# A graph layer with mixing and experts: the last pass written out, its bias row added in the first pass, and the mix placed ahead of the output product

**Profile.** How to read it: one execution, slowest core, us unless ns; L and a number is a source line. 1 busy time by engine, 2 the same in 40 slices (tenths; PEclk the granted TensorE clock), 3 DMA queues, 4 the chain that set the end, 5 groups by cost and what they waited for, 6 DMA issues and landing times. The chain is left out here.

```text
span 2767.1 us, 46813 instructions
## 1 busy us (share of the span) xinstructions
PE 2555.6 (92%) x13418; PEld 2131.2 (77%) x13418; DVE 1651.8 (60%) x3948; ACT 1067.0 (39%) x2080; POOL 1207.4 (44%) x1584
## 2 busy tenths in 40 slices
PE   5999999999999999959799976999786999999998
PEld 5888888888888888847588865888665777777776
DVE  4554545545455454436455654555556888888886
ACT  2233232332323223224344433444335555555553
POOL 2443344433434334327222273222466666665662
PEclk9999999999999999979899988999897999999999
DMA  5223221232212322156677765777555344444441
GB/s 141 60 60 96 75 67 59 59 101 69 67 59 62 101 71 63 45 136 102 201 237 239 226 133 130 240 238 237 155 93 151 112 132 129 126 124 135 123 123 53
DMA packets 147023, 334.19 MB, mean 121 GB/s; under 512 B 61815, under 2 KB 61879, under 8 KB 144191
## 3 DMA queue, kind: packets, MB, share of 16 engines
q1 hardware_dynamic: 107264, 302.24, 36.1%
q0 software_dynamic: 39680, 31.02, 6.4%
HBM read 153.69 MB, written 179.25 MB: 120 GB/s over the span
## 5 line engine op out<-in xcount | busy, mean ns | idle before, releaser
L558 DVE SCALAR_TENSOR_TENSOR a_ztl<-a_ring,a_zb,a_zth 128x500 fp32r<-128x500 f32 x160 | 116.5, 738 | 347.8 <-ACT a_zth L471 347.8
L87 PE MATMUL l_pp<-w_self_h,l_hth 128*125 128x512 f32 x640 | 267.2, 418 | 0.3 <-DVE l_htl L870 0.2
L89 PE MATMUL a_ring<-a_xth,a_w_lo 128*128 128x500 f32 x640 | 254.1, 397 | 0.0
L89 PE MATMUL l_pp<-w_self_h,l_htl 128*125 128x512 f32 x640 | 253.9, 397 | 0.0
L88 PE MATMUL l_pp<-w_self_l,l_hth 128*125 128x512 f32 x640 | 253.3, 396 | 0.0
L87 PE MATMUL a_ring<-a_xth,a_w_hi 128*128 128x500 f32 x640 | 249.3, 390 | 4.2 <-issue 4.2
L88 PE MATMUL a_ring<-a_xtl,a_w_hi 128*128 128x500 f32 x640 | 249.0, 389 | 0.0
L493 ACT ACTIVATE a_gz<-a_ring 125x256 f32<-125x256 f32 x320 | 122.2, 382 | 303.0 <-PE a_ring L89 302.8
L875 DVE TENSOR_TENSOR l_pout<-l_pp,bias 125x512 f32<-125x512 f32 x160 | 110.7, 692 | 214.1 <-PE l_pp L89 214.1
L887 ACT ACTIVATE l_h<-l_pin,l_rnorm 125x512 f32<-125x512 f32 x160 | 115.8, 723 | 263.7 <-POOL l_rnorm L850 263.7
L848 POOL TENSOR_SCALAR l_floor<-l_ss 125x1 f32<-125x1 f32 x160 | 38.4, 240 | 395.0 <-DVE l_junk L862 395.0
(11 more groups left out here) (234 smaller groups left out, 7537.2 us busy)
## 6 DMA issues: line engine op xcount, KB each, us to landing
l_pin<-kept_p SPq DMA_DIRECT2D x80, 448.0 KB
kept_h<-l_h SPq DMA_DIRECT2D x80, 448.0 KB
kept_p<-l_pout SPq DMA_DIRECT2D x80, 448.0 KB
a_x<-in_x SPq DMA_DIRECT2D x20, 896.0 KB
kept_h<-a_xn SPq DMA_DIRECT2D x40, 448.0 KB
kept_p<-a_pout SPq DMA_DIRECT2D x40, 448.0 KB
kept_phi_q<-a_phq SPq DMA_DIRECT2D x40, 448.0 KB
d_pin<-kept_p SPq DMA_DIRECT2D x40, 448.0 KB
```

Source lines behind the costliest of these rows:

```text
L87: pe.matmul(out, a_hi, b_hi, start=first, stop=False)
L89: return pe.matmul(out, a_lo, b_hi, start=False, stop=last)
L558: dve.scalar_tensor_tensor(zt[1][:, m, :], ring[m][:, 0:GT], zb[:, i, m:m + 1], zt[0][:, m, :].bitcast(F32), ALU.add, ALU.subtract).then_i ...
```

**Old kernel.**

| what | value |
|---|---|
| time, median of 3 runs | 2772.61 us (2770.97 to 2775.47) |
| the profiled execution: its own time, its span | 2769.31 us, 2767.1 us |
| TensorE busy, whole span | 2555.6 us (92%) |
| VectorE, ScalarE, GpSimd busy, whole span | 60%, 39%, 44% |
| first pass, 200 to 600 us: TensorE, VectorE, GpSimd busy | 399.19, 203.91, 165.89 us of 400; DMA share 0.24 |
| last pass, 2300 to 2600 us: TensorE, VectorE, GpSimd busy | 291.01, 257.97, 184.34 us of 300; DMA share 0.42 |
| granted TensorE clock in both of these stretches | 1.00 |

**Computes.**

```python
xn = _layernorm(x)
x = x + _gnn(xn, src, dst, W_self, W_neigh, b) + _mix(xn[None], Wq, bq, ..., Wp, bp, ...)[0]
x = x + _ffn(_layernorm(x)[None], Wg, W1, b1, W2, b2)[0]

def _mix(x, ...):
    q, k, v = split(x @ Wq + bq), split(x @ Wk + bk), split(x @ Wv + bv)
    phi_q, phi_k = sketch(gamma_q * q + beta_q), sketch(gamma_k * k + beta_k)
    out = (phi_q @ (phi_k.T @ v)) / (phi_q @ phi_k.sum(rows) + 1e-6)
    return out @ Wp + bp
```

**Patch.** The steps of the last pass are no longer looped. The first pass adds the bias bp to x (on GpSimd, after the normalization has read x), and stores x + bp to a new tensor `xb` in HBM; the next group's x is loaded when that store has landed. The last pass loads `xb` in place of x, has no bias matmul in the mix, and makes the mix ahead of the output product. Cut: the declarations, the waits' counts for one weight less, and the removed preparation of the bias rows in the last pass.

```diff
@@ first pass, SyncE
+            for l in range(3):
+                sp.dma_start(k.bias[:, l, :], arg["L0_gnn_b"][l:l + 1, :].partition_broadcast(P)).then_inc(rows_in, 16)
+            sp.dma_start(k.bp[:, :], arg["L0_mix_bp"]...).then_inc(rows_in, 16)
...
-            for l in range(3):
-                sp.dma_start(k.bias[:, l, :], arg["L0_gnn_b"][l:l + 1, :].partition_broadcast(P)).then_inc(rows_in, 16)
-            sp.dma_start(k.bp[:, :], arg["L0_mix_bp"]...).then_inc(rows_in, 16)
             def body(g):
+                sp.wait_ge(xb_done, J * (g + 1))
+                alone(sp, w.sp_waited)
+                for i in range(2):
+                    store_pair(sp, k.xb, x, g, 2 * i, xb_out)
                 sp.wait_ge(xn_done, J * (g + 1))
                 alone(sp, w.sp_waited)
-                if not is_last(g):
-                    load_group(sp, x, arg["x"], g + 1, x_in)
                 for i in range(2):
                     store_pair(sp, k.hs[0], xn, g, 2 * i, xn_out)
+                if not is_last(g):
+                    sp.wait_ge(xb_out, 64 * (g + 1))
+                    alone(sp, w.sp_waited)
+                    load_group(sp, x, arg["x"], g + 1, x_in)
@@ first pass, GpSimd
+            def add_row(g):
+                for j in range(J):
+                    pool.wait_ge(xn_done, J * g + j + 1)
+                    alone(pool, w.pool_waited)
+                    pool.tensor_tensor(x[:, j, :], x[:, j, :], k.bp[0:PT, :], ALU.add).then_inc(xb_done, 1)
             def body(g):
...
                     pool.tensor_tensor(k.kacc[:, :], k.kacc[:, :], phk[:, j % 2, :], ALU.add).then_inc(kacc_done, 1)
+                if not is_last(g):
+                    add_row(g + 1)
                 pool.wait_ge(edge_ready, 4 * (g + 1))
...
             rstds(0)
+            pool.wait_ge(rows_in, 64)
+            add_row(0)
             groups(pool, body)
@@ last pass
         def steps(eng, body):
-            tile_steps(eng, body, -6, NT + U, NT // U, per=U)
+            for s in range(-6, NT + U):
+                body(s, s % U)
@@ last pass, SyncE (also for the first loads)
-                    load_pair(sp, xin, arg["x"], group(n, jn) + 1, jn - 1, x_in[jn // 2])
+                    load_pair(sp, xin, k.xb, group(n, jn) + 1, jn - 1, x_in[jn // 2])
@@ last pass, TensorE: after the transposes to b_tq
+                if ok(s):
+                    pe.wait_ge(tq_lo, s + 1)
+                    need(pe, x2_done, s)
+                    for c in range(C):
+                        part = slice(c * PT, (c + 1) * PT)
+                        mm = three(pe, b_mix[0:PT, :], qt[0][:, j % 2, part], qt[1][:, j % 2, part], m_hi[:, c, :], m_lo[:, c, :], c == 0, c == C - 1)
+                    mm.then_inc(mix_full, 1)
                 n = s - U
                 if ok(n):
...
                     mm = pe.matmul(b_w2[0:PT, :], st[:, HC * PT:(HC + 1) * PT], w2[:, HC, :], start=False, stop=True)
                     mm.then_inc(out_full, 1)
-                if ok(s):
-                    pe.wait_ge(tq_lo, s + 1)
-                    need(pe, x2_done, s)
-                    pe.matmul(b_mix[0:PT, :], one[:, :], bp[:, :], start=True, stop=False)
-                    for c in range(C):
-                        part = slice(c * PT, (c + 1) * PT)
-                        mm = three(pe, b_mix[0:PT, :], qt[0][:, j % 2, part], qt[1][:, j % 2, part], m_hi[:, c, :], m_lo[:, c, :], False, c == C - 1)
-                    mm.then_inc(mix_full, 1)
```

More of the change, by code:

```diff
@@ L250, in build_pass_a @@
             "gz_done", "half_done", "phi_done", "ph_hi", "ph_lo", "kacc_done", "acc_done", "p1_done"))
-        xn_out = w.sem("xn_out")
+        xn_out, xb_done, xb_out = w.sem("xn_out"), w.sem("xb_done"), w.sem("xb_out")
         p_out = [w.sem(f"p_out{i}") for i in range(2)]
@@ L306, in _ @@
                                      arg[f"L0_mix_{z}G{m + 1}"]).then_inc(g_in, 16)
+            for l in range(3):
+                sp.dma_start(k.bias[:, l, :], arg["L0_gnn_b"][l:l + 1, :].partition_broadcast(P)).then_inc(rows_in, 16)
+            sp.dma_start(k.bp[:, :], arg["L0_mix_bp"].rearrange("(o n) -> o n", o=1).partition_broadcast(P)).then_inc(rows_in, 16)
             sp.dma_start(k.drow[0:PT, 0:E].bitcast(I32), arg["dst"].rearrange("(o e) -> o e", o=1).partition_broadcast(PT)).then_inc(edges_in, 16)
@@ L314, in _ @@
             wt.load(sp, 2)
-            for l in range(3):
-                sp.dma_start(k.bias[:, l, :], arg["L0_gnn_b"][l:l + 1, :].partition_broadcast(P)).then_inc(rows_in, 16)
-            sp.dma_start(k.bp[:, :], arg["L0_mix_bp"].rearrange("(o n) -> o n", o=1).partition_broadcast(P)).then_inc(rows_in, 16)
             def body(g):
+                sp.wait_ge(xb_done, J * (g + 1))
+                alone(sp, w.sp_waited)
+                for i in range(2):
+                    store_pair(sp, k.xb, x, g, 2 * i, xb_out)
                 sp.wait_ge(xn_done, J * (g + 1))
                 alone(sp, w.sp_waited)
-                if not is_last(g):
-                    load_group(sp, x, arg["x"], g + 1, x_in)
                 for i in range(2):
                     store_pair(sp, k.hs[0], xn, g, 2 * i, xn_out)
+                if not is_last(g):
+                    sp.wait_ge(xb_out, 64 * (g + 1))
+                    alone(sp, w.sp_waited)
+                    load_group(sp, x, arg["x"], g + 1, x_in)
                 for i in range(2):
@@ L339, in _ @@
             sp.wait_ge(xn_out, 64 * G)
+            sp.wait_ge(xb_out, 64 * G)
             for i in range(2):
@@ L1055, in build_pass_d @@
         b1_raw, b1 = w.sb("b1_raw", [P, FG]), w.sb("b1", [P, FG], F32R)
-        bp = w.sb("bp", [P, D], F32R)
         one_raw, one = w.sb("one_raw", [P, PT]), w.sb("one", [P, PT], F32R)
@@ L1112, in _ @@
                 load_pair(sp, qin, k.phi_q, 0, 2 * i, q_in[i])
-                load_pair(sp, xin, arg["x"], 0, 2 * i, x_in[i])
+                load_pair(sp, xin, k.xb, 0, 2 * i, x_in[i])
             sp.wait_ge(zeroed, 4)
@@ L1218, in body @@
                     if isinstance(s, int) and s == U:
-                        pe.wait_ge(w_lo, 5)
+                        pe.wait_ge(w_lo, 4)
                     pe.wait_ge(ts_lo, 2 * (n + 1))
@@ L1226, in body @@
                     mm.then_inc(out_full, 1)
-                if isinstance(s, int) and s == 0:
-                    pe.wait_ge(w_lo, 1)
-                if ok(s):
-                    pe.wait_ge(tq_lo, s + 1)
-                    need(pe, x2_done, s)
-                    pe.matmul(b_mix[0:PT, :], one[:, :], bp[:, :], start=True, stop=False)
-                    for c in range(C):
-                        part = slice(c * PT, (c + 1) * PT)
-                        mm = three(pe, b_mix[0:PT, :], qt[0][:, j % 2, part], qt[1][:, j % 2, part], m_hi[:, c, :], m_lo[:, c, :], False, c == C - 1)
-                    mm.then_inc(mix_full, 1)
                 n = s - 1
@@ L1255, in body @@
                 if isinstance(s, int) and s == 2:
-                    pe.wait_ge(w_lo, 3)
+                    pe.wait_ge(w_lo, 2)
                 n = s - 2
@@ L1271, in _ @@
         def _(act):
-            act.activation(bp[:, :], k.bp[:, :], ACT.Copy).then_inc(w_hi, 1)
             act.wait_ge(eps_set, 1)
@@ L1348, in _ @@
         def _(dve):
-            dve.wait_ge(w_hi, 2)
-            dve.tensor_tensor(bp[S:2 * S, :], k.bp[S:2 * S, :], bp[S:2 * S, :].bitcast(F32), ALU.subtract).then_inc(w_lo, 1)
             dve.wait_ge(expert_set, 1)
@@ L1355, in hidden_weights @@
             def hidden_weights():
-                dve.wait_ge(w_hi, 4)
+                dve.wait_ge(w_hi, 3)
                 dve.tensor_tensor(b1[S:2 * S, :], b1_raw[S:2 * S, :], b1[S:2 * S, :].bitcast(F32), ALU.subtract).then_inc(w_lo, 1)
@@ L1360, in output_weights @@
             def output_weights():
-                dve.wait_ge(w_hi, 5)
+                dve.wait_ge(w_hi, 4)
                 dve.tensor_tensor(w2_lo[:, :, :], w2_raw[:, 0:HC, :], w2[:, 0:HC, :].bitcast(F32), ALU.subtract).then_inc(w_lo, 1)
@@ L1514, in build @@
     k.hs = [dram(f"h{l}", [N, D]) for l in range(3)]
-    k.phi_q = dram("phi_q", [N, D])
+    k.phi_q, k.xb = dram("phi_q", [N, D]), dram("xb", [N, D])
     k.edges_sorted, k.dst_sorted = dram("edges_sorted", [E, 4]), dram("dst_sorted", [E + 2, 1])
```

**Predicted.** TensorE was taken to bound both touched passes. The last pass saves 19 + 15 - 10, about 24 us, and the first pays 9: 2772.6 - 24 + 9 = about 2757 us, range 2735 to 2790 us.

**Effect.** The kernel now needs 1.2% more time.

The change made the kernel slower: 2803.86 us, median of 4 runs (2798.12 to 2805.01), beside 2771.79 us for the kernel before; the ratio is 1.0117, with a 95% interval of 1.0105 to 1.0129.

What follows compares the result with a forecast made beforehand.

Steps and rivals of the forecast that it cites:

- The bias matmul's removal: Last pass: each of 80 tiles loses one TensorE matmul of 0.24 us, worth about 19 us.
- TensorE's idle time ahead of the output product: Last pass: mix matmuls placed before the output product should largely remove 22.2 us of idle time; 15 us counted as saved.
- The idle time ahead of the transposes of `d_y`: Last pass: VectorE must finish d_res before d_x, so the 13.7 us TensorE idles there grows by some 10 us.
- The load would land some 4 us late: First pass: next x load issued near 794 and landed near 800 us, so statistics start some 4 us late.
- VectorE would catch up before the sketch products: First pass: VectorE's idle time of 3 to 4 us absorbs the delay; TensorE loses at most 0.5 us in 19 groups, 9 us.
- The strongest way to the other side: First pass: load 2 us later stalls 19 groups about 2.5 us each, 47 us against 24 saved, about 2796 us; slower overall 0.22.
- Writing the pass out: Last pass: unlooping is worth nothing by itself, since no TensorE wait inside the loop is put down to issuing.

**Why the prediction was wrong.**

It forecast 2757 us: 24 us saved in the last pass and 9 us paid in the first. Measured were 2803.86 us, slower by 32. The main cause is the first pass. SyncE now issues the load of the next group's x behind the stores of x plus bias and of the normalized rows, so VectorE gets x about 5 us late (5.19 us in the group read). TensorE, which had almost no idle time in this pass, loses about 1.6 us in each of 18 groups and 5.5 us in the first, 35.0 us by the traces. With the store of x plus bias moved to the middle of the group and the load put ahead of the other stores, the ratio to the kernel before fell from 1.0117 to 1.0027, 25 us. The second cause is that the last pass gave nothing for it: with the last pass changed and the first pass left alone the kernel took 2763.86 us beside 2767.06.

- *The bias matmul's removal was to be worth 80 x 0.24 = 19 us, because TensorE bounds the last pass.* This step failed. The matmuls did go, and TensorE's busy time fell by 24 us in the whole trace, but the last pass shortened by 2.7 us. TensorE was 97% busy there, and that was read as the limit. The limit was a cycle through GpSimd, ScalarE and VectorE, 7.97 us a tile in the changed kernel, with none of the removed matmuls in it. It is opened by moving two small operations on GpSimd, the norm of a later tile (`floor`, `rnorm`), ahead of the four that make the scale and shift of `d_y` (`var` to `shift`); by the changed kernel's timeline that takes about 2 us out of the cycle. With this the changed kernel gained 30 us (ratio 1.0007 in place of 1.0117), and the kernel before gained 10 us (0.9962). The size may well have been right: with the exchange in both kernels the last pass of the changed one is 21.3 us shorter (649.4 beside 670.7 us), by the removal and the new order together.
- *TensorE's idle time ahead of the output product, 22.2 us, should largely go.* It fell to 8.1 us, as forecast, but this was no gain: idle time moved to the transposes of `d_y`.
- *The idle time ahead of the transposes of `d_y` was to grow by 10 us, because the output product now ends last and VectorE makes `d_res`, which needs it, before `d_x`.* It grew by 44 us, from 13.7 to 58.1. The order is not the cause of the time: with TensorE's old order put back the ratio was the same (1.0116). `d_y` is late because ScalarE makes `d_h` ahead of it and `d_h` waits for GpSimd.
- *The load would land some 4 us late.* It was 5.2 us, close. *VectorE would catch up before the sketch products, leaving at most 0.5 us a group, 9 us in all.* This step failed too, as the term that was mis-sized: it was 1.6 us a group and 35.0 us in all. The deadline was taken to be VectorE's own first work on the sketch. The earlier one is the ring: TensorE's third pair of sketch products needs the third bank, whose bias row stands behind the statistics and the normalization on VectorE.
- *The strongest way to the other side: with a load 2 us later still, 47 us lost in the first pass and 2796 us in all.* The late load as the cause was right. But it was about 1 us later than reckoned and not 2, the loss was 35 us, and the 24 us set against it did not come; so that its time is near the measured one is in part luck.
- *Writing the pass out should be worth nothing by itself.* This holds against a loop without a stall: with the last pass looped again and one VectorE copy added ahead of the loop the ratio was that of the changed kernel, 1.0117. But the other edits take one VectorE instruction away ahead of the loop, and looped without that copy they cost 33 us more (ratio 1.0238), most of it VectorE's 5.7 us of issuing at each of the loop's five returns (28.6 us). Written out, the kernel has no return to stall at.

**What to carry to other kernels.**

An engine that is busy 97% of a stage need not be its limit. Before pricing work taken from it, follow the engine's waits (here `d_y`) back until the chain either reaches that engine's products or closes on itself elsewhere; an in-order engine that makes an unhurried result ahead of an urgent one can be part of such a cycle, and an exchange of two operations may be worth more than the work removed. A store that must land before a buffer is loaded again belongs as early in the period as its data is ready, and the load belongs ahead of stores that nothing waits for: here the eight issues ahead of it, and not the landing, put it back in all but the first group. The deadline for a late load is the first buffer that the bottleneck wants back, not the late engine's own next task. When one edit of a looped program moves the time by a per cent for no reason in the data, look for issue stalls at the loop's return before explaining it.

**What the runs showed of the hardware.**

The time of a loop can depend on one instruction far ahead of it. VectorE stalled 5.7 us at each of the five returns in the stretch read when one instruction was missing ahead of the loop, and not at all with it; the instruction queue moved 29 packets in place of 5 in 360 us. It happened with the loop body of before and with that of after alike. TensorE's granted clock fell with it: over 2250 to 2650 us it was 0.96 and 0.97 in the two kernels with the stall, and 1.00 in the others. In the changed kernel, looped, it was 0.53 in 2320 to 2327 us, after TensorE had waited 4.86 us behind a return.

The Trainium skill, "Runtime: NRT & Kernel Launch", section "Instruction fetch mechanics", says that an engine holds only two blocks of its program and fetches ahead in sequence, so that a taken branch to a block outside that window stalls until it is fetched. The runs agree with it: the stalls come with instruction traffic at the loop's return, and one instruction ahead of the loop decides whether they come. Where the blocks' borders lie in these programs was not read from any trace, so that the loop here fits in one case and not in the other is argued, not shown.
